# One matmul with 64 columns of weights in place of two with 32, in the statistics of a recurrent layer's output

## The chip, the core and the metric

The program runs on one core of a Trainium2 chip. The metric is the device time of one execution in microseconds. The engines of the core work beside each other and wait for each other by semaphores: PE (TensorE, matmuls), PEld (its weight loads, shown as an engine of their own), DVE (VectorE), ACT (ScalarE), POOL (GpSimd) and SP (SyncE, which here only issues DMAs).

## What is computed

A hybrid of two layers on `x` of 32 images, 128 channels and 32 x 32 places; the places are a sequence of 1024 steps. Layer 0 normalises `x`, projects it to 256 inputs (with tanhshrink), runs a recurrence of 512 states over the 1024 steps, and adds the projection of the states to 128 channels to `x`. Layer 1 normalises each place over its channels and goes through a sparse attention with a mask that depends on spikes, and then through experts. Cut to what matters here:

```
# layer 0: the recurrence and its output
for l in range(1024):
    h = tanh(xgate[l] + h @ w_hh.T)                  # 32 x 512
    y[l] = x[l] + h @ w_out.T + b_out                # 32 x 128 channels
# layer 1, what is needed of each place before the attention
m = mean(y[l], channels);  s = var(y[l], channels)
t = (y[l] - m) / sqrt(s + 1e-5)
cur = t @ Ws + bs                                    # one number per image and step
mem = decay * mem + cur;  spike = mem >= 1;  mem = 0 where spike
```

For each step and image the kernel therefore needs three sums over the 128 channels of `y`: the mean, the product with the spike weights (their own mean taken off, so that the place's mean drops out), and the mean of the squares.

## The kernel before, in words

`build` runs the stages one after the other: `load_and_norm`, `rnn_layer`, `build_mask`, `attention`, `route`, `experts`, `combine`. The change lies in `rnn_layer`, the longest of them.

`rnn_layer` works in 128 blocks of T = 8 steps; a block has 8 x 32 = 256 columns (step and image). Each engine has its list of work for a block, written out by hand in `pe_block`, `act_block`, `dve_block` and `pool_block`; nothing is reordered by a planner. On PE each step s of a block holds 48 matmuls of the recurrence in f16 (`mm`, L414: 128 x 128 weights, 32 moving columns, with the state and the weights split in a high and a low part), into two halves `ps_ha` and `ps_hb`. ACT applies tanh to each half twice (L492 for the high part of the state, L494 in f32 for the rest), DVE makes the low part (L574), and the next step of PE waits for these: `hi_ready` and `lo_ready` of both halves.

Behind the 48 matmuls of a step, `pe_block` places other work of PE for neighbouring blocks: the output projection of the block before in steps 0 and 1 (`pe_yproj`, L389), the input projection in step 2 (`pe_inproj`, L363), the gates in steps 3, 4, 6 and 7 (`pe_xgate`, L378), and in step 5 the statistics of the block before (`pe_stats`, L396 to L403). After the loop the last block's projection and statistics come once more by themselves (L669 to L671).

`pe_stats` waits for `y` (written by DVE in step 2, L537), then runs two f32 matmuls (L399): the weights are `stat_w[:, 0, :]`, 32 equal columns of 1/128, and `stat_w[:, 1, :]`, 32 equal columns of the spike weights; the results go to output partitions 0 to 31 and 32 to 63 of `ps_y`. Then it waits for `ysq` (DVE in step 3, L544) and runs a third one (L402) with the 32 mean columns again, to partitions 64 to 95. That one raises `stp_ready`. In step 6 ACT copies the 96 partitions to `rows` (L480), SP moves one row of each 32 into `sm` (L349 to L351), and POOL and DVE compute the normalisation and the spikes from it. `stat_w` is a tile of 128 x 2 x 32, so both sets of weights lie next to each other in memory (L762, L763).

Of the kernel before, what the change touches and what calls it, by code (L numbers as in the profile page):

```python
# [27 lines left out]
B, C, L = 32, 128, 1024  # L28
# [3 lines left out]
T = 8  # L32
# [171 lines left out]
def rnn_layer(nc, d, x_sb, scale_cb, shift_cb, ln_r, spikes):  # L204
# [11 lines left out]
    with ExitStack() as ctx:  # L216
# [10 lines left out]
        stat_w = st.sb("stat_w", [C, 2, 32])  # L227
# [42 lines left out]
        y, ysq, xn_s = (w_stage[:, k, 0:T * B].rearrange("c (t b) -> c t b", b=B) for k in range(3))  # L270
# [18 lines left out]
        ps_y = st.ps("ps_y", [128, 512])  # L289
# [47 lines left out]
        with nc.Block() as block:  # L337
# [57 lines left out]

            def pe_stats(pe, g):  # L396
                pe.wait_ge(y_ready, g + 1)
                for i in range(2):
                    nc.tensor.matmul(ps_y[32 * i:32 * i + 32, 0:T * B], stat_w[:, i, :],  # L399
                                     y.rearrange("c t b -> c (t b)"), start=True, stop=True)  # L400
                pe.wait_ge(ysq_ready, g + 1)
                nc.tensor.matmul(ps_y[64:96, 0:T * B], stat_w[:, 0, :], ysq.rearrange("c t b -> c (t b)"),  # L402
                                 start=True, stop=True).then_inc(stp_ready, 1)  # L403

            def pe_block(pe, g, p, ahead1=True, ahead2=True, behind=True):
                for s in range(T):
# [37 lines left out]
                    if s == 5 and behind:  # L444
                        pe_stats(pe, g - 1)
# [198 lines left out]
            @block.tensor  # L644
            def _(pe):
                pe.wait_ge(loaded, 16 * NLOADS)

                nc.tensor.matmul(ps_y[:, 0:1], mean_w[:], ws[:]).then_inc(mean_ready, 1)
                pe.wait_ge(bound_step, 2)
                for m in range(KI):  # L650
                    last = nc.tensor.matmul(ps_z[:, m, 0:1], inp[:, 0, m * 128:(m + 1) * 128], xn_max[:],
                                            start=(m == 0), stop=True, skip_group_check=True)
                last.then_inc(mean_ready, 1)
                pe.wait_ge(setup, SETUP)
                for half in range(2):
                    for odd in range(2):
                        last = nc.tensor.matmul(ps_h[half][odd][:].rearrange("q g m t b -> q (g m t b)"),
                                                zeros[:, 0:128], zeros[:], start=True, stop=True)
                last = nc.tensor.matmul(ps_z[:].rearrange("q k n -> q (k n)"), zeros[:, 0:128], zeros[:],
                                        start=True, stop=True)  # L660
                last.then_inc(bits_set, 1)
                pe_inproj(pe, 0)
                pe_inproj(pe, 1)
                for n in range(4):
                    pe_xgate(pe, 0, 0, n)
                run(pe, lambda e, g, p: pe_block(e, g, p, near(g + 1), near(g + 2), near(g - 1)))
                for half in range(2):
                    pe.wait_ge(lo_ready[half], L + 1)
                pe_yproj(pe, NBLK - 1, 1, 0)  # L669
                pe_yproj(pe, NBLK - 1, 1, 1)  # L670
                pe_stats(pe, NBLK - 1)  # L671
# [1145 lines left out]
```

## Time and profile before

| | |
|---|---|
| time, three runs | 3005.14, 3007.92 (median), 3011.26 us |
| the profiled execution's own time | 3010.03 us |
| its span, first to last instruction | 3007.3 us |
| PE busy, share of the span | 2788.6 us, 93% |
| PEld busy | 2524.1 us, 84% |
| ACT busy | 2053.2 us, 68% |
| DVE busy | 1736.9 us, 58% |
| POOL busy | 719.7 us, 24% |

The busy times are unions over the whole span. The ends of matmul records are modelled, and matmuls overlap; the distance from one start to the next says more than a duration. The recurrence takes the span's stretch from about 135 to 2031 us; the stages before and after it are loads, attention, routing, experts and the final sum.

### The profile page before, as it was taken

How to read it: one execution, taken by the hardware profiler on the slowest of the kernel's cores; microseconds unless marked ns; L12 is line 12 of the kernel's file. 1: busy time of each engine (PE TensorE's matmuls, PEld its weight loads, DVE VectorE, ACT ScalarE, POOL GpSimd, SP SyncE). 2: the span in 40 equal slices, each digit the busy share in tenths (PEclk: the TensorE clock that was granted, in tenths of full speed). 3: DMA queues.
4: the chain of work that ended last, by engine and by line, in shares of the span. 5: the costliest groups of instructions: out<-in, count | busy, mean ns of one | idle time of the engine just before them, and what ended most of it. 6: DMA issues, size and time to landing. Idle time of an engine off the chain costs nothing. (4 is left out here: it accounts for less than half of the span.)

```text
span 3007.3 us, 152845 instructions
## 1 busy us (share of the span) xinstructions
PE 2788.6 (93%) x64703; PEld 2524.1 (84%) x64703; DVE 1736.9 (58%) x9555; ACT 2053.2 (68%) x6698; POOL 719.7 (24%) x1225
## 2 busy tenths in 40 slices
PE   0699999999999999999999999995999999899775
PEld 0699999999999999999999999994888888899331
DVE  6555555555555555555555555545777778566115
ACT  4477777777777777777777777763888888566100
POOL 0122222222222222222222222222111111232000
PEclk9999999999999999999999999997999999999558
DMA  6000000000000000000000000001111110001768
GB/s 251 3 4 5 5 5 5 5 5 5 5 5 5 5 5 5 5 5 5 5 5 5 5 5 5 5 4 44 36 36 36 36 36 16 31 36 43 254 234 333
DMA packets 64107, 116.04 MB, mean 39 GB/s; under 512 B 24480, under 2 KB 30176, under 8 KB 63296
## 3 DMA queue, kind: packets, MB, share of 16 engines
q1 hardware_dynamic: 50800, 86.80, 8.1%
q10 hardware_dynamic: 10320, 11.09, 1.2%
q8 instruction: 508, 8.32, 1.2%
q0 software_dynamic: 2304, 8.39, 0.7%
q14 instruction: 175, 1.43, 0.2%
HBM read 79.51 MB, written 26.35 MB: 35 GB/s over the span
## 5 line engine op out<-in xcount | busy, mean ns | idle before, releaser
L574 DVE CUSTOM_DVE_ANT_1 h_parts<-ps_ta,h_parts 128x64 f16<-128x64 f32 x1024 | 230.0, 225 | 659.7 <-ACT ps_ta L494 658.6
L492 ACT ACTIVATE h_parts<-ps_ha,z_undo 128x64 f16<-128x64 f32 x1024 | 318.3, 311 | 319.6 <-PE ps_ha L414 282.9
L414 PE MATMUL ps_ha<-h_parts,w_hi 128*128 128x32 f16 x8192 | 519.5, 177 | 0.1
L414 PE MATMUL ps_ha<-h_parts,w_lo 128*128 128x32 f16 x8192 | 514.8, 176 | 0.0
L414 PE MATMUL ps_hb<-h_parts,w_lo 128*128 128x32 f16 x8192 | 514.8, 176 | 0.0
L414 PE MATMUL ps_hb<-h_parts,w_hi 128*128 128x32 f16 x8192 | 514.5, 176 | 0.0
L414 PEld LDWEIGHTS ps_ha<-h_parts,w_hi 128*128 128x128 f16 x8192 | 395.1, 96 | 62.4 <-issue 52.3
L414 PE MATMUL ps_ha<-h_parts,w_hi_s 128*128 128x32 f16 x8192 | 368.9, 176 | 0.5 <-DVE none L574 0.5
L414 PE MATMUL ps_hb<-h_parts,w_hi_s 128*128 128x32 f16 x8192 | 359.6, 176 | 0.0
L414 PEld LDWEIGHTS ps_hb<-h_parts,w_hi 128*128 128x128 f16 x8192 | 349.8, 96 | 0.0
L414 PEld LDWEIGHTS ps_ha<-h_parts,w_lo 128*128 128x128 f16 x8192 | 349.7, 96 | 0.0
L414 PEld LDWEIGHTS ps_hb<-h_parts,w_lo 128*128 128x128 f16 x8192 | 349.6, 96 | 0.0
L574 DVE CUSTOM_DVE_ANT_1 h_parts<-ps_tb,h_parts 128x64 f16<-128x64 f32 x1024 | 230.0, 225 | 181.5 <-ACT ps_tb L494 180.6
L492 ACT ACTIVATE h_parts<-ps_hb,z_undo 128x64 f16<-128x64 f32 x1024 | 322.1, 315 | 0.0
L611 POOL TENSOR_TENSOR ln_t<-sm 32x8 f32<-32x8 f32 x128 | 25.3, 197 | 1148.8 <-DMA sm<-rows 1148.8
L494 ACT ACTIVATE ps_tb<-ps_hb,z_undo 128x64 f32<-128x64 f32 x1024 | 295.8, 289 | 0.0
L414 PEld LDWEIGHTS ps_ha<-h_parts,w_hi_s 128*128 128x128 f16 x8192 | 284.6, 96 | 2.1 <-DVE none L574 0.8
L494 ACT ACTIVATE ps_ta<-ps_ha,z_undo 128x64 f32<-128x64 f32 x1024 | 285.5, 279 | 0.0
L414 PEld LDWEIGHTS ps_hb<-h_parts,w_hi_s 128*128 128x128 f16 x8192 | 277.2, 96 | 0.0
L620 POOL TENSOR_TENSOR ln_t<-ln_t,half_neg 32x8 f32<-32x8 f32 x128 | 209.5, 1636 | 180.3 <-DVE ln_t L548 180.3
L563 DVE SCALAR_TENSOR_TENSOR mem<-memp 32x1 f32<-32x1 f32 x1024 | 207.2, 202 | 5.4
L378 PE MATMUL ps_ha<-inp_lo,i_hi 128*128 128x128 f16 x1024 | 185.4, 219 | 0.0
(275 smaller groups left out, 7869.2 us busy)
## 6 DMA issues: line engine op xcount, KB each, us to landing
w<-in_w SPq DMA_DIRECT2D x32, 1024.0 KB
x_sb<-in_x SPq DMA_DIRECT2D x8, 2048.0 KB, 22.9
r_b<-s_ln SPq DMA_DIRECT2D x32, 512.0 KB, 3.5
out_y<-x_sb SPq DMA_DIRECT2D x32, 512.0 KB, 6.3
s_wn<-wn POOLq DMA_DIRECT2D x16, 512.0 KB, 3.0
wn_c<-s_wn ACTq DMA_DIRECT2D x16, 512.0 KB, 4.8
sm<-rows SPq DMA_DIRECT2D x384, 1.0 KB, 2.0
w_stage<-in_L_conv_w_hh SPq DMA_DIRECT2D x1, 1024.0 KB, 5.2
```

The lines of the kernel that those rows point to most:

```text
L378: last = nc.tensor.matmul(ps_h[half][odd][:, p, m % 2], w[:, k, m * 128:(m + 1) * 128], steps, start=False, stop=False, skip_group_check=True)
L414: ins = nc.tensor.matmul(ps_h[half][i][:, p, m % 2, s // 2, :], w[:, k, m * 128:(m + 1) * 128], hx[q][:, k, r, :], start=False, stop=last, ...
L492: nc.scalar.activation(h_hi[p][:, 2 * half:2 * half + 2, s, :], z, ACT.Tanh, scale=z_undo[:, 0:1]).then_inc(hi_ready[half], 1)
L494: nc.scalar.activation(h[half][:], z, ACT.Tanh, scale=z_undo[:, 0:1]).then_inc(h_ready[half], 1)
L563: nc.vector.scalar_tensor_tensor(mem[:], memp[:, s:s + 1], 1.0, memp[:, s:s + 1], ALU.is_lt, ALU.mult).then_inc(mem_ready, 1)
L574: nc.vector.tensor_tensor_reduce(h_lo[p][:, 2 * half:2 * half + 2, s, :], h[half][:], h_hi[p][:, 2 * half:2 * half + 2, s, :], H_SCALE, -3 ...
L611: ch.step(nc.gpsimd.tensor_tensor(ln_t[:, 0, :], mean, mean, ALU.mult))
L620: ch.step(nc.gpsimd.tensor_tensor(r, ln_t[:, 2, :], half_neg[:], ALU.pow))
```

## The change

In `pe_stats` the loop over two matmuls becomes one matmul: its weights are both halves of `stat_w` side by side, 64 columns, and its results go to output partitions 0 to 63 in one instruction. What stands in each partition is the same as before. The third matmul, the waits and the semaphore stay as they are.

```diff
             def pe_stats(pe, g):
                 pe.wait_ge(y_ready, g + 1)
-                for i in range(2):
-                    nc.tensor.matmul(ps_y[32 * i:32 * i + 32, 0:T * B], stat_w[:, i, :],
-                                     y.rearrange("c t b -> c (t b)"), start=True, stop=True)
+                nc.tensor.matmul(ps_y[0:64, 0:T * B], stat_w[:].rearrange("c i m -> c (i m)"),
+                                 y.rearrange("c t b -> c (t b)"), start=True, stop=True)
                 pe.wait_ge(ysq_ready, g + 1)
                 nc.tensor.matmul(ps_y[64:96, 0:T * B], stat_w[:, 0, :], ysq.rearrange("c t b -> c (t b)"),
                                  start=True, stop=True).then_inc(stp_ready, 1)
```

## Rows read from the trace of the kernel before

**Rows 1.** The page: its head, PE's busy tenths in 40 slices, and its granted clock in tenths.
```profile
span 3007.3 us, 152845 instructions
...
PE   0699999999999999999999999995999999899775
...
PEclk9999999999999999999999999997999999999558
```

**Rows 2.** Windows over the recurrence: stretch, length, busy (x count) by engine, clock, DMA.
```profile
140.00:1084.00 944.00, 943.62 (x28747) 901.37 (x28743) 527.33 (x3572) 732.47 (x2648) 270.35 (x504) 1.00 0.02 5
1084.00:2028.00 944.00, 942.89 (x28697) 899.57 (x28694) 526.13 (x3590) 727.51 (x2638) 265.65 (x498) 1.00 0.02 5
```

**Rows 3.** Waits, 140 to 2028 us: first of PE, first of PEld (total, times, longest).
```profile
PE ps_y L389 <- DVE none L574: 0.9, 1, 0.9
...
PEld ps_ha L414 <- issue: 51.9, 126, 0.4
```

**Rows 4.** Lines by form, whole span: shape, count | busy us, mean ns | idle before.
```profile
L414 PEld LDWEIGHTS ps_ha<-h_parts,w_hi 128*128 128x128 f16 x8192 | 395.1, 96 | 62.4 <-issue 52.3 <-ACT h_parts L492 0.2
...
L399 PE MATMUL ps_y<-w_stage,stat_w 128*32 128x256 f32 x512 | 80.1, 391 | 0.7 <-DVE w_stage L537 0.7
L402 PE MATMUL ps_y<-w_stage,stat_w 128*32 128x256 f32 x256 | 79.2, 391 | 0.0
```

**Rows 5.** Timeline of PE, one group: start us, length us, instruction, weights rows*columns, moving operand.
```profile
1005.01 0.35 PE L414 MATMUL ps_hb<-h_parts,w_hi_s 128*128 128x32 f16 x8
...
1005.19 0.18 PE L414 MATMUL ps_hb<-h_parts,w_hi_s 128*128 128x32 f16 x1
1005.30 0.41 PE L399 MATMUL ps_y<-w_stage,stat_w 128*32 128x256 f32 x2
1005.31 0.40 PE L402 MATMUL ps_y<-w_stage,stat_w 128*32 128x256 f32 x1
1005.54 0.39 PE L399 MATMUL ps_y<-w_stage,stat_w 128*32 128x256 f32 x2
1005.55 0.38 PE L402 MATMUL ps_y<-w_stage,stat_w 128*32 128x256 f32 x1
1005.86 0.19 PE L414 MATMUL ps_ha<-h_parts,w_hi 128*128 128x32 f16 x1
```

**Rows 6.** Timeline of PEld, the weight load behind the same group.
```profile
1005.86 0.10 PEld L414 LDWEIGHTS ps_ha<-h_parts,w_hi 128*128 128x128 f16 x1 [0.41 <-issue]
```

**Rows 7.** Timeline of PE in the attention, 2300.3 to 2301.4 us.
```profile
2300.36 0.39 PE L1035 MATMUL ps_o<-pt,vt 128*128 128x128 f32 x2
...
2300.81 0.63 PE L1009 MATMUL ps_s<-lk,qt 128*128 128x275 f32 x2
2301.28 0.27 PE L1019 MATMUL ps_t<-ident,pr 128*128 128x128 f32 x1
```

**Rows 8.** Instructions on tile ps_y: count, duration in ns min/median/max, first and last start.
```profile
L399 PE MATMUL ps_y<-w_stage,stat_w x512: 379/391/403, 136.8 to 2030.5; 128*32 128x256 f32 x171
```

**Rows 9.** Timeline of PE, 2075.72 to 2075.76 us: from 19 columns to 128.
```profile
2075.55 0.27 PE L997 MATMUL ps_p<-wvx,lk 128*19 128x128 f32 x1
2075.75 0.39 PE L1009 MATMUL ps_s<-lk,qt 128*128 128x147 f32 x1
```

**Rows 10.** Instructions of two lines of the attention, as rows 8.
```profile
L997 PE MATMUL ps_p<-wvx,lk x64: 272/279/286, 2075.4 to 2540.8; 128*19 128x128 f32 x64
...
L1009 PE MATMUL ps_s<-lk,qt x512: 288/395/500, 2075.8 to 2552.5; 128*128 128x275 f32 x150, 128*128 128x147 f32 x21
```

**Rows 11.** Timeline of PE in the experts, 2819.55 to 2819.60 us.
```profile
2819.17 0.44 PE L1609 MATMUL ps_eo<-w,he_t 128*32 128x128 f32 x4
2819.54 0.44 PE L1612 MATMUL ps_eo<-b,ones_e 1*32 1x128 f32 x4
```

**Rows 12.** Timeline of ACT and of DVE behind step 5 of the block of rows 5.
```profile
1005.41 0.32 ACT L492 ACTIVATE h_parts<-ps_hb,z_undo 128x64 f16<-128x64 f32 x1
...
1005.93 0.22 DVE L574 CUSTOM_DVE_ANT_1 h_parts<-ps_tb,h_parts 128x64 f16<-128x64 f32 x1 [0.18 <-ACT ps_tb L494]
```

**Rows 13.** Timeline of ACT, step 6 of the same block: the copy of the statistics.
```profile
1008.06 0.64 ACT L480 COPY rows<-ps_y 96x256 f32<-96x256 f32 x1
```

## The prediction

> **What bounds the kernel now.** I read the page first, for which engine is full and where. PE's strip of 40 slices reads 9 from the third slice to the 27th of a span of 3007.3 us [rows 1]; that is the recurrence, where the changed lines run. Then the windows view over two halves of it, 140 to 1084 and 1084 to 2028 us: PE is busy 943.62 and 942.89 of 944.00 us in each at a granted clock of 1.00 (the full level of 2.4 GHz), ACT 732 and 728, DVE 527 and 526 [rows 2]. Then the waits of that stretch, longest first: PE's list begins with 0.9 us, in one wait, for another engine; the only large entry is the weight loads' 51.9 us of "issue" in 126 waits of 0.4 us at the most [rows 3]. So the recurrence ends when PE's own queue ends: a microsecond put on PE there is a microsecond of the kernel, and one taken off is a gain. The chain of waits on the page covers only the last microseconds and says nothing here.
>
> The 126 waits of 0.4 us are the place of the change. The lines view gives the 128 x 128 weight load that opens a step's w_hi group 52.3 us of "issue" idle before it [rows 4]; 52.3 / 127 = 0.41 us, once per block. The timeline of one block shows what that is [rows 5, 6].
>
> **How the three statistics matmuls run now.** L399 has 512 records and L402 256 [rows 4]: 128 blocks, so each f32 matmul is two passes. In rows 5 the first passes of all three start at 1005.30, 1005.30 and 1005.31, the second passes at 1005.54, 1005.54 and 1005.55. The three, each with 32 columns of weights at its own 32 output partitions, run beside each other: the two of L399 are busy 80.1 us in all, and L402 alone, half as many, 79.2 [rows 4]. So the group costs what one f32 matmul costs. From its first start to the next w_hi matmul is 1005.86 - 1005.30 = 0.56 us. The reader is to see that the second matmul of L399 is all but free: its start lies within 0.01 us of the first.
>
> The parts of the 0.56 us: 0.24 us from first to second pass, 0.01 us between the three, 0.31 us from the last second pass to the next w_hi matmul [rows 5]. How much of it is streaming? A pass of 275 f32 columns takes half of 2301.28 - 2300.81 = 0.47 us, 0.235 us, and four passes of 128 columns take 2300.81 - 2300.36 = 0.45 us, 0.11 each [rows 7]. By proportion a pass of 256 columns is 0.22 us. The first pass is 0.02 longer: its weight load is not ahead of it, as its duration of 403 against 379 ns shows [rows 8]. The last is 0.09 longer: PE goes from 32-column weights back to 128-column ones, and no load of the new kind starts while passes of the old kind run (PEld idle 0.41 us, [rows 6]). The same price stands at another change of width, from 19 columns to 128 in the attention: 2075.55 to 2075.75, 0.20 us for a pass of 128 columns, which streams 0.11 [rows 9]. Into the group: the eight last w_hi_s matmuls start from 1005.01 to 1005.19, 0.025 us apart, and the group 0.11 us after the last, 0.08 more [rows 5].
>
> **The change part by part.**
> Removed: one f32 matmul with 32 columns, two passes and two loads per block. As it runs beside another one, its price is its offset, 0.006 us (half of 0.01), 0.8 us over 127 blocks.
> Added: the matmul that is left loads 64 columns. No row shows a 64-column load. The unhidden part of a first load is 14 ns for 19 columns (286 against 272), 24 for 32 (403 against 379), 105 for 128 (500 against 395) [rows 8, 10]; on that line 64 columns cost about 50 ns, 26 more than now. A 32-column price would be the floor (+0), the 128-column one the ceiling (+80 ns). I take 26.
> Changed: the ysq matmul (L402) keeps 32 columns, so now two widths meet in one group. No row shows 64 beside 32 columns, so both bounds: at one end they run together as the three do now (+0); at the other each change of width waits until PE is empty, which every change of width in the rows does. That includes one between two narrow forms in the experts: 128 rows by 32 columns to 1 row by 32, 2819.17 to 2819.54, four matmuls each way [rows 11]. There the clock reads 5 tenths (slice 38 of the strip, [rows 1]), so a 128-column pass is about 0.22 us, and the rest is 0.13 to 0.15 us. I take the second end, with 0.09 us for the change as in the recurrence's own rows.
> Then one group costs 0.24 + 0.03 = 0.27 (first pass of 64 columns with its load), 0.31 (second pass and the change to 32 columns), 0.24 (first pass of L402), 0.31 (its second and the change to 128): 1.13 us against 0.56, +0.57 us a block.
>
> The Trainium skill, TensorEngine Tiling (Array Packing), Key Properties, says both that different tiles can load and multiply in parallel, and that changing the tiling mode, not just the tile, drains TensorE. The rows agree with both so far, by the 0.01 us between the three and the 0.09 us at each change of width; whether 64 and 32 columns count as two modes is what no row here shows. By the first sentence the sum would be about +3 us, by the second the +72 us below.
>
> **On the path or beside it.** 127 of the 128 groups stand inside the loop, between steps 5 and 6 of a block, with PE full before and after. Could a longer group be absorbed? Step 6 needs the hidden state of step 5: ACT wrote its second half of h_hi by 1005.73 (1005.41 and 0.32) and DVE the second half of h_lo by 1006.15 (1005.93 and 0.22) [rows 12]. PE starts the step at 1005.86 behind the group, not behind ACT, and meets no wait in it; 0.57 us later everything is there before it begins. So no wait stands there that could be given back. The other way: the copy of the statistics (L480) ran at 1008.06, two microseconds after the sums were there at 1005.93 (1005.55 and 0.38), and behind the tanhs of step 6, which move with PE [rows 5, 13]; so nothing new is late on ACT, and rows, SP and POOL follow as before. The last group, after the loop, stands between waits for y and for ysq; it is one of 128, and I leave it out.
>
> **Sum.** 127 x 0.57 = 72 us. The profiled execution took 3010.03 us, 2.7 us around a span of 3007.3 [rows 1], so 3082; the median of the three runs is 2.1 us below it, so 3080 us (+2.4%).
>
> **Rivals.**
> A, the two widths run together. For it: three column groups do so now, and 0 to 63 and 64 to 95 don't overlap. Against: every change of width in the rows is a full stop. Then only the wider load stays: 127 x (0.026 - 0.006) = +2.5 us, 3010 us, no change that can be told. It is decided by whether L402's first pass starts within 0.01 us of the 64-column one.
> B, apart, but with one of the changes free: if 64 columns come without the 0.08 us at the entry, and their load then ahead too (0.05), +0.44 a block, 56 us, 3064; if 64 to 32 goes without the 0.09, +0.48, 61 us, 3069; with both +0.35, 44 us, 3052. For it: no row has 64 columns. Against: even the 19 columns of rows 9 pay.
> C, faster: A together with a free entry, 127 x (0.08 + 0.05 - 0.02 - 0.02) = 11 us less, 2997. It asks that 64 columns count as full width when entered and as narrow beside L402, and the two contradict each other.
> D, the group is hidden by a wait that I overlook: 3008. Against: PE is busy in 1886.5 of 1888 us [rows 2].
>
> **How the numbers follow.** Forecast (apart, both changes paid) 0.71, B 0.14, A 0.10, D 0.01, C 0.04. The forecast's own upper end: the change costs 0.15 as in the experts, not 0.09, and the second 64-column load isn't ahead either (0.05): +0.68, 86 us, 3094. Range 3050 to 3095: it holds the forecast and B, some 0.83, and leaves out A, C and D. A difference of 0.2% (6 us) is about what can be told here: slower 0.85, same 0.11, faster 0.04.
>
> **What will show it.** The timeline of a group: 64-column passes 0.24 to 0.27 us apart, L402's first pass 0.31 us after the second of them and its second 0.24 later, the next w_hi matmul 1.1 us after the group's start. The weight loads' "issue" idle in the recurrence doubles to about 100 us, half of it at L402. PE is still busy 99.9% of the recurrence, its clock 1.00, and the recurrence ends near 2103 in place of 2031. Wrong would be: L402 within 0.01 us of the 64-column start (A); the 64-column start 0.025 us after the last w_hi_s matmul (B); or new PE waits for ACT or DVE in step 6.

## The result

The changed kernel takes 3068.73 us (median of 6 runs, 3064.38 to 3073.18) against 3006.11 us (6 runs, 3004.38 to 3011.26). The ratio is 1.0207, 95% interval 1.0196 to 1.0219: 2.1% slower, 62.6 us. Foretold were 3080 us, +72.

One group of the statistics in the changed kernel, from the timeline of PE, answers to [rows 5] (line numbers are one lower behind the edit: L398 is the merged matmul, L401 the ysq one, L413 the recurrence):

```profile
1017.52 0.18 PE L413 MATMUL ps_hb<-h_parts,w_hi_s 128*128 128x32 f16 x1
1017.62 0.43 PE L398 MATMUL ps_y<-w_stage,stat_w 128*64 128x256 f32 x1
...
1017.89 0.38 PE L398 MATMUL ps_y<-w_stage,stat_w 128*64 128x256 f32 x1
1018.20 0.40 PE L401 MATMUL ps_y<-w_stage,stat_w 128*32 128x256 f32 x1
...
1018.44 0.38 PE L401 MATMUL ps_y<-w_stage,stat_w 128*32 128x256 f32 x1
1018.75 0.19 PE L413 MATMUL ps_ha<-h_parts,w_hi 128*128 128x32 f16 x1
```

Read the starts: 0.27, 0.31, 0.24 and 0.31 us from one to the next. Four passes stand one behind the other where before the passes of three matmuls lay on top of each other, in two layers; from the first start to the next w_hi matmul it is 1.13 us where it was 0.56. The ysq matmul no longer starts beside the first one but 0.31 us behind the last 64-column pass, 0.09 us more than a pass streams (0.22).

The weight loads show the second stop. The same group in the timeline of PEld, and below it the waits of PEld over the recurrence, 140 to 2088 us (answers to [rows 6] and [rows 3]):

```profile
1018.20 0.14 PEld L401 LDWEIGHTS ps_y<-w_stage,stat_w 128*32 128x32 f32 x2 [0.39 <-issue]
1018.75 0.10 PEld L413 LDWEIGHTS ps_ha<-h_parts,w_hi 128*128 128x128 f16 x1 [0.41 <-issue]
```

```profile
PEld ps_ha L413 <- issue: 51.9, 126, 0.4
PEld ps_y L401 <- issue: 48.5, 126, 0.4
```

The old entry is unchanged, and one of the same size has come in front of L401.

**Where the 62.6 us are.** The two groups differ by 0.5625 us (medians of the starts, 1.1275 and 0.565), 71.4 us over 127 blocks. But a block of eight steps, from w_hi start to w_hi start, grew only from 14.961 to 15.470 us (medians over the trace), 0.509. So 0.0535 us a block came back. Step 7 of the kernel before shows where, in the timelines of PE and of DVE two steps behind the group of [rows 5] (w_hi_s are the weights that meet h_lo, the low part of the state):

```profile
1008.25 0.25 PE L414 MATMUL ps_ha<-h_parts,w_lo 128*128 128x32 f16 x4
1008.35 0.41 PE L414 MATMUL ps_ha<-h_parts,w_hi_s 128*128 128x32 f16 x8
...
1008.60 0.18 PE L414 MATMUL ps_hb<-h_parts,w_hi 128*128 128x32 f16 x1
```

```profile
1008.19 0.23 DVE L574 CUSTOM_DVE_ANT_1 h_parts<-ps_tb,h_parts 128x64 f16<-128x64 f32 x1 [0.18 <-ACT ps_tb L494]
```

Step 7 of the changed kernel, two steps behind its group, again PE and DVE:

```profile
1021.14 0.25 PE L413 MATMUL ps_ha<-h_parts,w_lo 128*128 128x32 f16 x4
1021.24 0.35 PE L413 MATMUL ps_ha<-h_parts,w_hi_s 128*128 128x32 f16 x8
1021.44 0.25 PE L413 MATMUL ps_hb<-h_parts,w_hi 128*128 128x32 f16 x4
```

```profile
1020.69 0.23 DVE L573 CUSTOM_DVE_ANT_1 h_parts<-ps_tb,h_parts 128x64 f16<-128x64 f32 x1 [0.18 <-ACT ps_tb L493]
```

The same eight matmuls take 0.41 us before and 0.35 after. Before, the fifth of them needs the second half of h_lo, which DVE writes from 1008.19 to 1008.42. In the median block it starts 0.066 us after the fourth and not 0.025, and the sixth 0.039 after that. In the changed kernel that half is written by 1020.92, 0.42 us ahead of the fifth. So PE waits for DVE in all but a few blocks of the kernel before, and the busy shares of [rows 2] show next to nothing of it. The waits view of [rows 3] has three of these waits, the longest, as the second entry of PE's list:

```profile
PE ps_ha L414 <- DVE none L574: 0.5, 3, 0.2
```

From the first step of the recurrence (in the kernel before it starts at 111.9 us, not at about 135) to the start of the last one, the whole account is 71.4 - 6.8 (0.0535 x 127) - 2.1 = 62.5 us; measured in the two traces are 1912.5 and 1975.2, 62.7. The 2.1 us are eleven single blocks of the kernel before that are 0.06 to 0.30 us longer than the median; the changed kernel has none. The two profiled spans, 3007.3 and 3066.6, differ by less, some 59, as the profiled execution of the kernel before took 3.5 us longer outside the recurrence.

### The profile page after: what moved, and what is told of

Its sections match the earlier page's. It is cut to its first block and busy times, and to the rows that moved or that the text cites. A ratio compares the mean times of both kernels' runs of the same rounds, so it can differ in the third digit from the quotient of the medians.

```text
span 3066.6 us, 152333 instructions
## 1 busy us (share of the span) xinstructions
PE 2847.1 (93%) x64447; PEld 2533.6 (83%) x64447; DVE 1733.8 (57%) x9555; ACT 2066.3 (67%) x6698; POOL 718.2 (23%) x1225
## 5 line engine op out<-in xcount | busy, mean ns | idle before, releaser
L413 PE MATMUL ps_ha<-h_parts,w_hi 128*128 128x32 f16 x8192 | 519.5, 177 | 0.1
L413 PE MATMUL ps_ha<-h_parts,w_lo 128*128 128x32 f16 x8192 | 514.8, 176 | 0.0
L413 PE MATMUL ps_hb<-h_parts,w_lo 128*128 128x32 f16 x8192 | 514.7, 176 | 0.0
L413 PE MATMUL ps_hb<-h_parts,w_hi 128*128 128x32 f16 x8192 | 514.4, 176 | 0.0
L413 PEld LDWEIGHTS ps_ha<-h_parts,w_hi 128*128 128x128 f16 x8192 | 395.3, 96 | 61.9 <-issue 52.3
L413 PE MATMUL ps_ha<-h_parts,w_hi_s 128*128 128x32 f16 x8192 | 361.0, 176 | 0.0
L413 PE MATMUL ps_hb<-h_parts,w_hi_s 128*128 128x32 f16 x8192 | 359.5, 176 | 0.0
L413 PEld LDWEIGHTS ps_ha<-h_parts,w_lo 128*128 128x128 f16 x8192 | 349.7, 96 | 0.0
L413 PEld LDWEIGHTS ps_hb<-h_parts,w_hi 128*128 128x128 f16 x8192 | 349.7, 96 | 0.0
L413 PEld LDWEIGHTS ps_hb<-h_parts,w_lo 128*128 128x128 f16 x8192 | 349.6, 96 | 0.0
L413 PEld LDWEIGHTS ps_ha<-h_parts,w_hi_s 128*128 128x128 f16 x8192 | 277.8, 96 | 0.7
L413 PEld LDWEIGHTS ps_hb<-h_parts,w_hi_s 128*128 128x128 f16 x8192 | 277.2, 96 | 0.0
```

The lines of the kernel that those rows point to most:

```text
L413: ins = nc.tensor.matmul(ps_h[half][i][:, p, m % 2, s // 2, :], w[:, k, m * 128:(m + 1) * 128], hx[q][:, k, r, :], start=False, stop=last, ...
```

## Experiments

The first three ask whether unequal widths are the cost, the others what came back.

**Both matmuls at 64 columns** (e1), from the changed kernel:

```diff
-                nc.tensor.matmul(ps_y[64:96, 0:T * B], stat_w[:, 0, :], ysq.rearrange("c t b -> c (t b)"),
-                                 start=True, stop=True).then_inc(stp_ready, 1)
+                nc.tensor.matmul(ps_y[64:128, 0:T * B], stat_w[:].rearrange("c i m -> c (i m)"),
+                                 ysq.rearrange("c t b -> c (t b)"), start=True, stop=True).then_inc(stp_ready, 1)
```

> The changed kernel, with the ysq matmul at 64 columns too (its second 32 result rows, partitions 96 to 127, are written and never read). Theory W (two widths in one group are run apart, each change of width empties PE): now all have one width, so the first passes of both start within 0.01 us, the group from its first start to the next w_hi matmul takes 0.27 + 0.01 + 0.31 = 0.59 us, 0.03 more than the kernel before, part of it given back by the wait in step 7: 3006 to 3010 us. Rival L (a 64-column f32 matmul is dear by itself and runs beside nothing): 0.27 + 0.22 + 0.22 + 0.31 = 1.0 us, 3050 to 3060. Rival Y (the ysq matmul is held back by its wait or its output tile, not by the width): as the changed kernel, 1.13 us, 3068.

Measured: 3007.24 us, ratio to the kernel before 1.0001 (0.9992 to 1.0011). Its group, timeline of PE:

```profile
1005.21 0.43 PE L398 MATMUL ps_y<-w_stage,stat_w 128*64 128x256 f32 x1
1005.22 0.43 PE L401 MATMUL ps_y<-w_stage,stat_w 128*64 128x256 f32 x1
1005.48 0.38 PE L398 MATMUL ps_y<-w_stage,stat_w 128*64 128x256 f32 x1
1005.49 0.38 PE L401 MATMUL ps_y<-w_stage,stat_w 128*64 128x256 f32 x1
1005.80 0.19 PE L413 MATMUL ps_ha<-h_parts,w_hi 128*128 128x32 f16 x1
```

There are more columns of weights than in the changed kernel, and it takes 61 us less. The two run beside each other, 0.01 us apart, as soon as they have one width. So L and Y fall: a 64-column matmul is not dear by itself, and the ysq matmul is held neither by its wait nor by its tile.

**Two of 32 and one of 64** (e3), from the kernel before; nothing is merged, only the ysq matmul is widened:

```diff
-                nc.tensor.matmul(ps_y[64:96, 0:T * B], stat_w[:, 0, :], ysq.rearrange("c t b -> c (t b)"),
-                                 start=True, stop=True).then_inc(stp_ready, 1)
+                nc.tensor.matmul(ps_y[64:128, 0:T * B], stat_w[:].rearrange("c i m -> c (i m)"),
+                                 ysq.rearrange("c t b -> c (t b)"), start=True, stop=True).then_inc(stp_ready, 1)
```

> The kernel before, with only the ysq matmul at 64 columns (partitions 96 to 127 written and never read). Theory W: the two of 32 run together, then a change to 64: 0.24 + 0.01 + 0.31 + 0.27 + 0.31 = 1.14 us, as long as the changed kernel though no matmul was merged: 3069. If only a wide matmul ahead of narrow ones blocks, or the merging itself is what costs: 0.59 us, 3006 to 3010.

Measured: 3072.15 us, ratio 1.0219 (1.0196 to 1.0243). From its timeline of PE, the second passes of the two with 32 columns and the first of the one with 64:

```profile
1002.89 0.39 PE L399 MATMUL ps_y<-w_stage,stat_w 128*32 128x256 f32 x2
1003.20 0.43 PE L402 MATMUL ps_y<-w_stage,stat_w 128*64 128x256 f32 x1
```

It is 0.31 us again, now from narrow to wide. The time is 3 us over the 3069 expected, in two runs; its median block, 15.477 us, is only 0.007 over the changed kernel's, so the rest is not the group's. The loss needs neither the merging nor a wide matmul in front: two widths in one group are enough.

**Everything at 128 columns** (e2), from the changed kernel. The weights become 128 wide, with zeros where the other matmul's results go, and the two accumulate (the lines that widen and fill `stat_w` are left out):

```diff
-                nc.tensor.matmul(ps_y[0:64, 0:T * B], stat_w[:].rearrange("c i m -> c (i m)"),
-                                 y.rearrange("c t b -> c (t b)"), start=True, stop=True)
+                nc.tensor.matmul(ps_y[:, 0:T * B], stat_w[:, 0, :], y.rearrange("c t b -> c (t b)"),
+                                 start=True, stop=False, skip_group_check=True)
                 pe.wait_ge(ysq_ready, g + 1)
-                nc.tensor.matmul(ps_y[64:96, 0:T * B], stat_w[:, 0, :], ysq.rearrange("c t b -> c (t b)"),
-                                 start=True, stop=True).then_inc(stp_ready, 1)
+                nc.tensor.matmul(ps_y[:, 0:T * B], stat_w[:, 1, :], ysq.rearrange("c t b -> c (t b)"),
+                                 start=False, stop=True, skip_group_check=True).then_inc(stp_ready, 1)
```

> The changed kernel with both matmuls at 128 columns: weights mean, spike, zeros for y and zeros, mean, zeros for ysq, accumulated in one output. Four passes as in the changed kernel, but no change of width. Theory W: from the last w_hi_s matmul to the next w_hi matmul 0.03 + 4 x 0.22 = 0.90 us, with up to 0.1 more where the first load shows, against 1.23 in the changed kernel and 0.67 before; 0.06 of it is given back in step 7: 3028 to 3040 us. If the changes of width are free and the four passes are the whole cost (rival P): no gain over the changed kernel, 3068.

Measured: 3034.63 us, ratio 1.0098 (1.0081 to 1.0115). Timeline of PE, the way into the group and then its passes from the second on:

```profile
1001.53 0.35 PE L413 MATMUL ps_hb<-h_parts,w_hi_s 128*128 128x32 f16 x8
1001.73 0.68 PE L398 MATMUL ps_y<-w_stage,stat_w 128*128 128x256 f32 x2
```

```profile
1002.03 0.38 PE L398 MATMUL ps_y<-w_stage,stat_w 128*128 128x256 f32 x1
1002.24 0.38 PE L401 MATMUL ps_y<-w_stage,stat_w 128*128 128x256 f32 x1
...
1002.46 0.38 PE L401 MATMUL ps_y<-w_stage,stat_w 128*128 128x256 f32 x1
1002.67 0.25 PE L413 MATMUL ps_ha<-h_parts,w_hi 128*128 128x32 f16 x4
```

There are four passes here too, but from the second on it is 0.21 to 0.22 us from each to the next, the step to w_hi included. The first takes 0.30, and the 0.08 more I put down to its load of 128 columns; it starts 0.025 us behind the last w_hi_s matmul. From that matmul to the next w_hi it is 0.97 us, against 1.23 in the changed kernel. So P falls: the changed kernel's three changes of width, with the loads that show behind them, cost 0.26 us more than four passes and the one load that shows. Set against the kernel before, which has two changes itself, the changed kernel's 0.56 us a block are two passes that no longer lie beside others (2 x 0.216 = 0.43), one change more (0.09) and the loads (0.027 for 64 columns, 0.024 for the one of L401 that now shows), less two offsets of 0.007 us between matmuls side by side: 0.56.

**DVE's inp one step earlier** (e4), from the kernel before; no matmul is touched:

```diff
-                    if s in (4, 5) and ahead2:
-                        dve_inp(dve, g + 2, s - 4)
...
                     if s == 3 and behind:
                         dve_ysq(dve, g - 1)
+                    if s in (3, 4) and ahead2:
+                        dve_inp(dve, g + 2, s - 3)
```

> The kernel before, with DVE's two halves of inp in steps 3 and 4 in place of 4 and 5; the matmuls are untouched. Theory G (the changed kernel got some 55 ns a block back: in step 7 of the kernel before PE waits for the second half of h_lo, which is late because ACT stood in step 5 before inp_hi, waiting for DVE's inp): the wait is gone, the fifth w_hi_s matmul of step 7 follows its neighbour after 0.025 us, 127 x 0.055 = 7 us less and up to 2 more from the eleven longer blocks: 2997 to 3000. Rival N (what the sum lacks is the difference between executions, or lies after the recurrence): 3006, and the gap of 0.066 us in step 7 stays.

Measured: 2997.26 us, ratio 0.9969 (0.9957 to 0.998): faster than both kernels. The waits of ACT over the recurrence tell why; first the kernel before, then this one:

```profile
ACT h_parts L492 <- PE ps_ha L414: 275.6, 512, 1.0
ACT inp_hi L469 <- DVE inp L515: 94.2, 124, 1.0
```

```profile
ACT h_parts L492 <- PE ps_ha L414: 364.9, 757, 1.0
ACT tz L463 <- PE ps_z L363: 19.9, 124, 0.2
```

In step 5 ACT stands 0.76 us (94.2 / 124) at inp_hi, waiting for DVE's second half of inp (the recurrence's input, two blocks ahead), and everything behind it on ACT comes later. Two rows of the kernel before, timeline of ACT, and the same two of this one:

```profile
1006.65 0.72 ACT L469 ACTIVATE inp_hi<-inp,s_xz 128x512 f16<-128x512 f32 x1 [0.75 <-DVE inp L515]
...
1007.28 0.29 ACT L492 ACTIVATE h_parts<-ps_ha,z_undo 128x64 f16<-128x64 f32 x1
```

```profile
1000.80 0.73 ACT L469 ACTIVATE inp_hi<-inp,s_xz 128x512 f16<-128x512 f32 x1
1001.85 0.31 ACT L492 ACTIVATE h_parts<-ps_ha,z_undo 128x64 f16<-128x64 f32 x1 [0.32 <-PE ps_ha L414]
```

Before, step 6's first tanh starts right behind inp_hi; here it has to wait 0.32 us for PE. Step 7 then reads

```profile
1003.33 0.35 PE L414 MATMUL ps_ha<-h_parts,w_hi_s 128*128 128x32 f16 x8
```

0.35 and not 0.41; the median block falls from 14.961 to 14.907 us, 0.054 x 127 = 6.9 us, and no long block is left, 2.1 more: 9.0 us, where the medians of the runs give 8.7. So G is shown, and N falls.

**The same edit on the changed kernel** (e5):

> The changed kernel with DVE's inp in steps 3 and 4, as the kernel before got it. Theory G (the wait in step 7 that the earlier inp removes is already gone here, since PE's longer step 5 covers it): nothing to gain, 3068 +- 3, block 15.47 us as without the edit. Rival H (the earlier inp is a gain of its own, of DVE or ACT, whatever PE waits for): 3059.

Measured: 3067.96 us, ratio 1.0206 (1.019 to 1.0222), with a median block of 15.470 us, to the nanosecond as without the edit, though ACT's 94.2 us at inp_hi are gone here too. The edit has nothing left to gain: the longer step 5 had already covered that wait. H falls.

**Both at 64 columns, with inp early** (e6), the edits of e1 and e4 together:

> Both matmuls at 64 columns and DVE's inp in steps 3 and 4 (partitions 96 to 127 written and never read). With the wait of step 7 gone nothing hides the wider load any more: the group takes 0.585 us against 0.565, so 127 x 0.02 = 2.5 us over the kernel before with the same edit (2997): about 3000. If equal widths cost no more at all: 2997.

Measured: 2999.77 us, ratio 0.9979 (0.9971 to 0.9988). The group takes 0.585 us and the block 14.927, 0.020 more than in e4, 2.5 us over 127 blocks. The intervals of e4 and e6 overlap, so the order of the two rests on the blocks. In e1 all but 0.006 of the 0.020 had hidden behind the wait of step 7: block 14.967 against 14.961.

## Why the prediction was right, and where it was not

- **What bounds.** Right in what it concluded: the time that the group took more came through to the kernel's time, but for the part named below. Wrong in a detail that mattered: that PE is busy 943.62 of 944.00 us [rows 2] was read as a queue that never stands. A record of these matmuls lasts 176 ns and they start 25 ns apart, so a hole of 55 ns between starts leaves PE busy. The 0.9 us with which PE's list of waits begins was read as its only wait for another engine, but the next entry, 0.5 us in three waits, stands at the very place. In the changed kernel the same window reads 944.00, at the same clock of 1.00:

```profile
140.00:1084.00 944.00, 944.00 (x27708) 880.31 (x27705) 509.40 (x3457) 715.90 (x2565) 261.73 (x488) 1.00 0.02 5
```

- **The three matmuls run as one.** Right: taking the second one away saved nothing that shows; with equal widths (e6 against e4) the merged form costs 0.020 us a block more, the load of 64 columns less the offset.
- **The wider load.** Foretold 26 ns over the 32-column one, on a line through 19, 32 and 128 columns [rows 8, 10]. Measured 27: 430 against 379 ns, where it was 403 against 379. The changed kernel, instructions on ps_y:

```profile
L398 PE MATMUL ps_y<-w_stage,stat_w x256: 379/404/430, 135.8 to 2091.1; 128*64 128x256 f32 x128
```

- **Two widths in one group.** Right: 0.27, 0.31, 0.24, 0.31, as foretold, 1.13 us in all. e1 and e3 show that it is the unequal width. Rival A falls with that. The Trainium skill, TensorEngine Tiling (Array Packing), Key Properties, says that changing the tiling mode drains TensorE. The trace agrees for 128 by 64 against 128 by 32, in both orders, at 0.09 us beyond the pass. The same section of the Trainium skill says that different tiles can load and multiply in parallel. The trace agrees where the widths are equal (0.01 us apart in e1 and before), and not where they differ (0.31 us).
- **On the path or beside it: the step that failed.** "So no wait stands there that could be given back" looked at step 6 alone. The wait stood in step 7: ACT late by inp_hi in step 5, the tanhs of step 6 late with it, h_lo late for step 7. The longer group delays PE, not ACT and DVE, so they catch up and the wait goes. With the long blocks it is worth 8.9 of the 72 us: 63 is left, and 62.6 is measured. The sum held this term at nothing: of the 11 us by which 3080 was too high it makes 8.9, and another 1.8 come from the median of the kernel before, 3007.92 then and 3006.11 with all six runs. The evidence was to be had beforehand, the 0.41 us of the eight w_hi_s matmuls and ACT's 94.2 us at inp_hi.
- **The rest.** Rival B falls, since all three changes were paid (0.106 us at the entry in both kernels, and 0.31 twice). Its second form, 64 to 32 without the 0.09, stands at 3069 us and so nearer to the measured time than the forecast's 3080: by the time alone the wrong mechanism would have won, and only the timeline decides. C falls too. D fails as it stands, but its condition, an overlooked wait, was met: the wait hides 0.055 us of the 0.56. The weight loads' issue idle came to 51.9 + 48.5 us, where "about 100" was foretold; the recurrence's last statistics matmul starts at 2091 us, not at 2103, by the same term and some 2 us at the recurrence's two ends.

The eleven long blocks of the kernel before begin on DVE. In block 32 (blocks counted from 0) ACT ends the second half's f32 tanh at 603.61 us, but DVE starts the low part at 603.93, 0.32 us later; one block further on it is 0.03 us (618.86 and 618.89):

```profile
603.32 0.29 ACT L494 ACTIVATE ps_tb<-ps_hb,z_undo 128x64 f32<-128x64 f32 x1
```

```profile
603.93 0.23 DVE L574 CUSTOM_DVE_ANT_1 h_parts<-ps_tb,h_parts 128x64 f16<-128x64 f32 x1 [0.47 <-ACT ps_tb L494]
```

In all eleven the first instruction of ACT and DVE that comes over 0.1 us late is one of DVE's, by 0.18 to 0.30 us, and in the changed kernel DVE is late at the same places of the same blocks, without a long block. They form three families, each 32 blocks apart (479 us before, 495 in the changed kernel). Where the wait of step 7 is gone (the changed kernel, e3, e4, e5, e6) there are none, in e2 four of 0.05 to 0.07 us; e1, with the wait still there, has eleven again. So they need DVE's lateness and the tight place together. What makes DVE late there stays open.

## What to carry to other kernels

Here small matmuls that share PE by columns were all but free beside each other (0.007 us each) only while all of them had the same number of columns, 32 or 64. So keep one width throughout such a group, and count the distances between starts, not instructions. Before merging, look whether the ones to be merged already start together: then there is nothing to gain. And where an engine reads as full, compare the length of equal groups of its instructions between steps (0.41 against 0.35 us here): a wait shorter than one record showed in no busy share and hardly in the list of waits, and it decided how much of the cost arrived.

## What was not expected

A cost on PE gave a part of itself back, 0.055 us a block, by letting ACT and DVE catch up. So the kernel before was not quite at PE's bound: moving DVE's two halves of inp, 0.46 us each, one step ahead made it 0.3% faster.
